# Graph layer with residual and norm: node features joined to the sums in the loop, fold by column halves behind the test

### Which function is being tuned?

```python
h = silu(silu(e @ W1 + b1) @ W2 + b2)          # e: [400000, 64]
g = sigmoid(silu(e @ G1 + g1) @ G2 + g2)
summed = segment_sum(h * g, dst, 12500)        # [12500, 64]
y = x + (x + summed)
out = (y - mean(y)) / sqrt(var(y) + 1e-5)      # over the 64 features
```

### Which lines change?

- The node features are loaded turned (64 features by 128 nodes), one block per loop body. GpSimd multiplies them by four and adds them to partitions 0 to 63 of `sums`, between the adds of the second and third chunk of a body. Centring, its sums and the addition behind the fold go away.
- The node ids are loaded per loop body, the window starts are clamped on GpSimd, and `bases` on VectorE is split into the first four chunks, before the bias preset, and the rest, in the step of chunk 1.
- The bias rows on GpSimd are taken from `bias_two`; the two loads of `bias_in` go away.
- On TensorE the fold stands in a branch right behind the test (`finish`). Each block is folded by two matmuls, of 64 nodes each, into the two column halves; the moving operand has 64 columns where it had 96. The groups go round eight PSUM banks where they went round four.
- ScalarE squares from PSUM and copies every other group to SBUF, where GpSimd multiplies it by the inverse deviation; the others VectorE multiplies straight from PSUM. The addition of epsilon is in the root's bias, and the root's table is loaded ahead of the fold.

The core of the diff:

```diff
         def folded(f):
-
-            return p_second[f // 2 % 2][:, f % 2, :, :].rearrange("p t d -> p (t d)")
-
-        def sweep(eng, chunk_work, sems, before=None, after=None, settle=None):
-
+            banks = [p[:, o, :, :].rearrange("p t d -> p (t d)") for p in p_second for o in range(2)]
+            banks += [p[:, o, :] for p in p_first for o in range(2)]
+            return banks[f % 8][:, 0:FINAL * D]
...
+            if finish:
+                with eng.If(most < 1):
+                    finish()
+                with eng.Else():
+                    work()
+                    finish()
+            else:
+                with eng.If(most > 0):
+                    work()
...
+                sp.wait_ge(x_added, j - 1)
+                load_nodes(j - 1)
+                sp.wait_ge(rel_ready, j)
+                load_dst_t(j)
...
+            def add_nodes(b):
+
+                pool.wait_ge(x_t_in, b * 16 + 16)
+                pool.tensor_tensor(x_t[:, :], x_t[:, :], fours[:, :].broadcast_to([D, P]), ALU.mult).then_inc(x_scaled, 1)
+                cols = bass.ds(b * P, P)
+                pool.wait_ge(x_scaled, b + 1)
+                pool.wait_ge(sums_added, b * (2 * BODY) + 4)
+                pool.tensor_tensor(sums[0:D, cols], sums[0:D, cols], x_t[:, :], ALU.add).then_inc(x_added, 1)
+
+            def add(b, s):
+                c = b * BODY + s
                 at = window_starts(c)
                 pool.wait_ge(sums_staged, c + 1)
                 for h in range(2):
+                    if s == 2 and h == 0:
+                        pool.wait_ge(x_added, b + 1)
                     wait(pool, sums_added, c * 2 + h)
                     pool.tensor_tensor(sums[:, bass.ds(at[h], WINDOW)], sums[:, bass.ds(at[h], WINDOW)],
                                        staged[s % 2][:, h, :], ALU.add).then_inc(sums_added, 1)
-
-            pool.wait_ge(sums_zero, 3)
+                if s == 1:
+                    add_nodes(b)
...
+            act.activation(warm[:, :], warm_rows[0:1, 0:1], ACT.Sqrt)
+            act.wait_ge(eps_ready, 1)
             for f in range(FINALS + 1):
                 if f < FINALS:
-                    act.wait_ge(y_ready, f + 1)
+                    act.wait_ge(fold_done, f + 1)
                     if f >= 2:
                         act.wait_ge(summed, f - 1)
-                    act.activation(sq[f % 2][:, :, :], x_n[:, f * FINAL:(f + 1) * FINAL, :], ACT.Square)\
+                    act.activation(sq[f % 2][:, :, :].rearrange("p b d -> p (b d)"), folded(f), ACT.Square, scale=0.125)\
                        .then_inc(squared, 1)
+                    if not is_direct(f):
+                        act.activation(y[:, f * FINAL:(f + 1) * FINAL, :].rearrange("p b d -> p (b d)"), folded(f), ACT.Copy)\
+                           .then_inc(y_copied, 1)
                 if f:
                     cols = slice((f - 1) * FINAL, f * FINAL)
-                    act.wait_ge(var_ready, f)
-                    act.activation(stat[:, 2, cols], stat[:, 1, cols], ACT.Sqrt).then_inc(std_ready, 1)
+                    act.wait_ge(summed, f)
+                    act.activation(stat[:, 1, cols], stat[:, 0, cols], ACT.Sqrt, bias=eps[:, 0:1]).then_inc(std_ready, 1)
...
-                    dve.memset(sums[:, 0:ZEROS[0]], 0.0).then_inc(sums_zero, 1)
+                    dve.memset(sums[:, 0:ZEROS[0]], 0.0).then_inc(sums_third_zero, 1)
+                    dve.wait_ge(firsts_in, 32)
+                    bases(slice(0, BODY))
                     dve.wait_ge(bias_two_in, 16)
                     dve.wait_ge(second_warm, 1)
                     preset(biased)
-                    bases()
-                    dve.wait_ge(dst_t_in[0], 16)
+                    dve.wait_ge(dst_t_in, 16)
                     dve.wait_ge(base_ready, 1)
                     relative(0)
...
+                if isinstance(j, int) and c == 1:
+                    bases(slice(BODY, CHUNKS))
...
-            def residual(f):
-                cols = slice(f * FINAL, (f + 1) * FINAL)
-                dve.wait_ge(fold_done, f + 1)
-                if f == 0:
-                    dve.wait_ge(x_centred, BLOCKS)
-                x_f = x_n[:, cols, :].rearrange("p b d -> p (b d)")
-                dve.tensor_tensor(x_f, x_f, folded(f)[:, 0:FINAL * D], ALU.add).then_inc(y_ready, 1)
-
             def variance(f):
                 cols = slice(f * FINAL, (f + 1) * FINAL)
                 dve.wait_ge(squared, f + 1)
                 dve.tensor_reduce(stat[:, 0, cols], sq[f % 2][:, :, :], AX.X, ALU.add).then_inc(summed, 1)
-                dve.wait_ge(summed, f + 1)
-                dve.tensor_scalar(stat[:, 1, cols], stat[:, 0, cols], 1.0 / D, EPS * SCALE * SCALE, ALU.mult, ALU.add)\
-                   .then_inc(var_ready, 1)
 
             def inverse(f):
                 cols = slice(f * FINAL, (f + 1) * FINAL)
                 dve.wait_ge(std_ready, f + 1)
-                dve.reciprocal(stat[:, 3, cols], stat[:, 2, cols]).then_inc(rstd_ready, 1)
-
-            for f in range(FINALS + 2):
+                dve.reciprocal(stat[:, 2, cols], stat[:, 1, cols]).then_inc(rstd_ready, 1)
+                if is_direct(f):
+                    dve.wait_ge(rstd_ready, f + 1)
+                    norm(dve, f, folded(f).rearrange("p (b d) -> p b d", d=D), direct_normed)
+
+            for f in range(FINALS + 1):
                 if f < FINALS:
-                    residual(f)
-                if 0 < f <= FINALS:
-                    variance(f - 1)
-                if f > 1:
-                    inverse(f - 2)
-            norm(dve, FINALS - 1, last_normed)
+                    variance(f)
+                if f:
+                    inverse(f - 1)
...
+            def finish():
+                pe.wait_ge(chunk_outside_ready, 1)
+                keep_warm(4)
+                pe.wait_ge(consts, 3)
+                pe.wait_ge(sums_added, HALVES)
+                pe.wait_ge(x_added, BLOCKS)
+                for f in range(FINALS):
+                    if f >= 8:
+                        pe.wait_ge(squared, f - 7)
+                        if is_direct(f - 8):
+                            pe.wait_ge(direct_normed, directs(f - 8))
+                        else:
+                            pe.wait_ge(y_copied, copies(f - 8))
+                    for b in range(FINAL):
+                        n = f * FINAL + b
+                        for o in range(2):
+                            nodes = slice(n * P + o * D, n * P + (o + 1) * D)
+                            last = pe.matmul(folded(f)[o * D:(o + 1) * D, b * D:(b + 1) * D], sums[:, nodes], fold[:, :],
+                                             start=True, stop=True, skip_group_check=True)
+                    last.then_inc(fold_done, 1)
...
-            pe.wait_ge(chunk_outside_ready, 1)
-            keep_warm(4)
-            pe.wait_ge(consts, 4)
-            pe.wait_ge(sums_added, HALVES)
-            for f in range(FINALS):
-                if f >= 4:
-                    pe.wait_ge(y_ready, f - 3)
-                for b in range(FINAL):
-                    n = f * FINAL + b
-
-                    last = pe.matmul(folded(f)[:, b * D:b * D + FOLD], sums[:, n * P:(n + 1) * P], fold[:, :],
-                                     start=True, stop=True, skip_group_check=True)
-                last.then_inc(fold_done, 1)
...
```

More of the change, by code:

```diff
@@ L23 @@
 SLOTS = 4
-NODE_LOADS = 7
-SCALE = D // 2
 ZEROS = SUM_COLS // 3, SUM_COLS * 2 // 3
@@ L30 @@
 FINALS = BLOCKS // FINAL
-FOLD = D + D // 2
+DIRECT = 2
 EPS = 1e-5
@@ L82, in build @@
         iota = sb("iota", [P, WINDOW])
-        fold = sb("fold", [P, FOLD])
+        fold = sb("fold", [P, D])
         x_in = [sb(f"x_in{s}", [P, HALF]) for s in range(SLOTS)]
@@ L107, in build @@
         sums = sb("sums", [P, SUM_COLS])
-        x_n = sb("x_n", [P, BLOCKS, D])
-        x_sum = sb("x_sum", [P, BLOCKS])
+        x_t = sb("x_t", [D, P])
+        fours = sb("fours", [D, 1])
+        y = sb("y", [P, BLOCKS, D])
         sq = [sb(f"sq{s}", [P, FINAL, D]) for s in range(2)]
-        stat = sb("stat", [P, 4, BLOCKS])
+        stat = sb("stat", [P, 3, BLOCKS])
+        eps = sb("eps", [P, 1])
         warm = sb("warm", [1, 1])
@@ L116, in build @@
         p_second = [ps(f"p_second{s}", [P, 2, 2 * TILES, D]) for s in range(2)]
-        w1_in, w2_in, b1_in, b2_in = sem("w1_in"), sem("w2_in"), sem("b1_in"), sem("b2_in")
+        w1_in, w2_in, b1_in = sem("w1_in"), sem("w2_in"), sem("b1_in")
         x_loaded = [sem(f"x_loaded{s}") for s in range(SLOTS)]
-        dst_t_in = [sem(f"dst_t_in{k}") for k in range(2)]
-        firsts_in, base_ready, starts_ready = sem("firsts_in"), sem("base_ready"), sem("starts_ready")
-        x_n_in, x_summed, x_centred = sem("x_n_in"), sem("x_summed"), sem("x_centred")
+        dst_t_in = sem("dst_t_in")
+        firsts_in, starts_in, base_ready, starts_ready = sem("firsts_in"), sem("starts_in"), sem("base_ready"), sem("starts_ready")
```

(114 more changed lines are left out.)

27 lines of the change are left out of this document (12 added, 15 removed).

### Where does the old version spend its time?

How to read it: one execution, slowest core, us unless ns; L and a number is a source line. 1 busy time by engine, 2 the same in 40 slices (tenths; PEclk the granted TensorE clock), 3 DMA queues, 4 the chain that set the end, 5 groups by cost and what they waited for, 6 DMA issues and landing times.

```text
span 995.0 us, 98251 instructions
## 1 busy us (share of the span) xinstructions
PE 973.7 (98%) x41763; PEld 754.2 (76%) x41765; DVE 864.8 (87%) x1928; ACT 833.6 (84%) x1208; POOL 294.9 (30%) x823
## 2 busy tenths in 40 slices
PE   7999999999999999999999999999999999999977
PEld 4677777777777777777777777777777777777767
DVE  6789888888988889889898898888888889888858
ACT  5788888888888888888888888888888888888844
POOL 5222232222322222222222222232222322322224
PEclk9999999999999999999999999999999999999989
DMA  6533343333333434433334343343333333333303
GB/s 218 185 111 110 106 114 106 109 113 105 112 110 107 114 106 108 113 106 114 106 107 114 106 111 110 106 114 107 109 112 105 112 109 108 114 105 110 112 2 130
DMA packets 60671, 111.40 MB, mean 112 GB/s; under 512 B 7281, under 2 KB 9457, under 8 KB 60530
## 3 DMA queue, kind: packets, MB, share of 16 engines
q1 hardware_dynamic: 59922, 111.02, 38.8%
q10 hardware_dynamic: 736, 0.20, 0.1%
HBM read 107.98 MB, written 3.21 MB: 112 GB/s over the span
## 4 chain that ended last, share of the span: by engine, by line
PE 97%; DVE 1%; issue 1%; DMA 0%; ACTq 0%; ACT 0%; DVEq 0%
PE p_second L595 37%; PE p_first L576 35%; PE p_first L607 18%; PE p_second L587 4%; PE p_second L688 2%; DMA bias_two<-b_second 0%; DVE base L453 0%; DVE p_second L374 0%; PE p_first L554 0%; ACTq L307 0%; DVE x_n L176 0%; DVE stat L530 0%; DVE msg L369 0%; DVE stat L532 0%; DVE x_n L525 0%
## 5 line engine op out<-in xcount | busy, mean ns | idle before, releaser
L281 POOL TENSOR_TENSOR sums<-sums,staged 128x48 f32 x784 | 271.7, 347 | 676.1 <-DVE staged L400 609.1
L595 PE MATMUL p_second<-w2g,hidden 64*64 64x64 f32 x25088 | 451.7, 219 | 5.6 <-issue 4.8
L595 PEld LDWEIGHTS p_second<-w2g,hidden 64*64 64x64 f32 x25088 | 439.8, 135 | 11.5 <-issue 4.9
L317 ACT ACTIVATE hidden<-p_first,b1g 128x1024 f32<-128x1024 f32 x392 | 438.8, 1119 | 3.4 <-PE p_first L576 3.3
L607 PEld LDWEIGHTS p_first<-onehot,msg 64*64 64x64 f32 x12544 | 268.8, 134 | 207.9 <-issue 192.7
L576 PE MATMUL p_first<-x_in,w1g 64*64 64x512 f32 x3136 | 424.1, 599 | 1.0 <-DMA x_in<-x_edges 0.9
L321 ACT ACTIVATE silu<-p_second 128x512 f32<-128x512 f32 x392 | 234.1, 597 | 128.2 <-PE p_second L595 103.2
L369 DVE SCALAR_TENSOR_TENSOR msg<-gate,silu 128x512 f32<-128x512 f32 x392 | 271.3, 692 | 71.4 <-ACT gate L322 64.6
L607 PE MATMUL p_first<-onehot,msg 64*64 64x48 f32 x12544 | 260.1, 217 | 2.4 <-DVE msg L369 2.1
L362 DVE TENSOR_TENSOR onehot<-iota,rel 128x384 f32<-128x384 f32 x392 | 234.2, 597 | 14.5 <-DVE rel L434 2.3
L374 DVE COPY p_second<-bias_two 128x1024 f32<-128x1024 f32 x196 | 238.6, 1217 | 2.5 <-DMA bias_two<-b_second 2.5
(11 more groups left out here) (48 smaller groups left out, 106.1 us busy)
## 6 DMA issues: line engine op xcount, KB each, us to landing
x_in<-x_edges SPq DMA_DIRECT2D x392, 256.0 KB, 2.7
x_n<-x_nodes SPq DMA_DIRECT2D x7, 448.0 KB, 4.7
out<-x_n SPq DMA_DIRECT2D x14, 224.0 KB, 1.9
dst_t<-dst_tiles SPq DMA_DIRECT2D x1, 1552.0 KB, 7.7
dst_first<-dst_firsts SPq DMA_DIRECT2D x2, 98.0 KB
w1g<-w_first ACTq DMA_DIRECT2D x1, 64.0 KB, 3.6
bias_two<-b_second ACTq DMA_DIRECT2D x1, 64.0 KB, 4.8
bias_in<-b_second ACTq DMA_DIRECT2D x2, 16.0 KB, 3.3
```

Source lines behind the costliest of these rows:

```text
L281: pool.tensor_tensor(sums[:, bass.ds(at[h], WINDOW)], sums[:, bass.ds(at[h], WINDOW)], staged[s % 2][:, h, :], ALU.add).then_inc(sums_adde ...
L317: act.activation(hidden[s % 2][:, :, :], p_first[s % 2][:, :, :], ACT.Silu, bias=b1g1[:, 0:1])\
L595: last = pe.matmul(p_second[s % 2][D * h:D * h + D, o, t, :], hidden[s % 2][rows, h, edges], w2g2[rows, :], start=False, stop=True, skip_g ...
```

### How long did it take before?

| what | us |
|---|---|
| time, median of 3 runs (lowest to highest) | 997.38 (994.78 to 999.64) |
| the profiled execution's own time | 996.54 |
| its span in the profile | 995.0 |
| TensorE matmul (PE) busy | 973.7 (98%) |
| TensorE weight load (PEld) busy | 754.2 (76%) |
| VectorE (DVE) busy | 864.8 (87%) |
| ScalarE (ACT) busy | 833.6 (84%) |
| GpSimd (POOL) busy | 294.9 (30%) |

### What happened to the run time?

Run time went down by 1.7%.

The changed kernel takes 980.64 us (median of 4 runs, 979.6 to 981.88) against 997.3 us before (median of 4): a ratio of 0.9834, 95% interval 0.9807 to 0.9861. It is faster by some 16.7 us.

The account below looks back on a forecast made before the run. TensorE was taken to set the pace in the loop, and VectorE in the new fold if the halves overlap. The sum was 997.4 - 7 (fold to store) - 1.5 (gap) - 2 (start) = 987 us, range 981 to 994 us.

Parts of the forecast that it names:

- VectorE's rate in the last stretch: Fold, fourteen groups: reduction 0.61 us, reciprocal 0.19, every second group a multiplication of at most 1.09; taken as 17.5 us in all.
- the gap behind the test: Between the test and the fold: placing the fold right behind the test should save about 1.5 of 4.33 us of issue.
- the column halves overlap: Fold on TensorE: two half-width products per block, in separate column halves, overlap as small tiles do, so TensorE stops being the limit.
- The row that the forecast read it from: Profile row of the 64x64 matmuls of L595: 219 ns each, but only 18 ns each of TensorE's time.
- The way to slower that was named: Fold: halves do not overlap, 392 passes at 0.12 us take 47 us, kernel near 1017 us; chance of slower 0.07.
- VectorE would be the next limit: Fold: with overlapping halves VectorE sets the pace, at most 1.35 us per group, 18.8 us for fourteen; 17.5 us taken.
- The stretch including the store: End of the kernel: fold, normalisation and store together shrink by some 7 us.
- ScalarE needs no more time than VectorE: Fold: ScalarE, with a square per group and a copy for half of them, should need no more than VectorE's 17.5 us.
- The early loads: Start, 20 to 30 us: loading ids and features in small turns relieves TensorE, busy only 6.21 of ten us; gain 2 us.
- The rest of `bases`: Start: most of `bases` now lands near the relieved stretch, given as the reason for counting only 2 us there.
- The loop was to give nothing: Main loop: TensorE is busy for 100.00 of 100 us; the VectorE and GpSimd changes are off its path, so nothing expected.

### Why the forecast had the direction right and the size too small

The main cause of the gain of 16.7 us is the last stretch, from the first fold matmul to the last multiplication: 27.68 us before, 16.55 us after. It needed two parts of the change at once: the fold by halves (each block of 128 nodes as two matmuls of 64 nodes, into the two column halves) and the shorter list of VectorE operations. With the fold alone put back to whole blocks the kernel took 988.7 us, with TensorE at 0.112 us for each of 196 passes; with the halves alone put into the kernel before it took 992.64 us, with VectorE at 1.33 us a group. Together they give 0.94 us a group, and 980.64 us.

The forecast of 987 us, 981 at the lowest, had the mechanism right. The steps that failed are the sizes of two of its terms: VectorE's rate in the last stretch, taken as 1.25 us a group and measured as 0.94 us, and the gap behind the test, of which 1.5 us were to go and 3.64 us went.

- That the column halves overlap was right. 110 of the half passes run in 3.38 us where nothing holds them up, 0.031 us each, so a block's four take 0.123 us where its two whole passes took 0.240 us, or 0.224 us at full clock. On overlapping halves the Trainium skill agrees (TensorEngine Tiling (Array Packing), Key Properties): different tiles can load weights and multiply in parallel. The row that the forecast read it from could not show it by itself, since records of whole blocks overlap too: 288 ns recorded, 0.12 us apart. The way to slower that was named, halves that wait for each other and a fold of 47 us, did not occur.
- That VectorE would be the next limit was right; its size was the term that missed most. The forecast took 17.5 us for fourteen groups, 1.25 us each, by adding whole durations with up to 1.09 us for the multiplication. Measured were 0.94 us, 13.2 us for fourteen. The chain of waits shows that the next VectorE instruction starts before the last one's recorded end: a reduction recorded with 0.60 us takes 0.48 to 0.53 us of the chain, a reciprocal of 0.19 us takes 0.11 us. And the multiplication from PSUM took 0.62 us; the row of 1.09 us was one that read and wrote SBUF. The stretch including the store was to shrink by 7 us and shrank by 11.13 - 1.64 = 9.5 us. How 23.57 - 17.5 = 6.1 us became 7 us the forecast did not say, and some 1.6 us of the 23.57 us were TensorE at half clock, which it did not see.
- That ScalarE needs no more time than VectorE was right, but narrowly: it was busy for 9.7 of the ten microseconds from 960 to 970 us, VectorE for 9.6.
- The gap behind the test was to shrink by 1.5 us and shrank by 3.64 us, from 4.33 to 0.69 us. With the fold put back behind the code of the second pass, which the test skips, the gap was 3.96 us. In all three traces with such a gap an instruction packet of 16 KB was fetched inside it, and TensorE started 1.4 to 1.5 us after the packet's end. The jump over that code is what cost, and the forecast had no row for how much of it would go. Only 2.0 us of the time came back in that run, since 1.5 us that the changed kernel loses behind its last multiplication went away: there an instruction packet stands among the last stores, which land after 3.0 us instead of 2.0 us. The Trainium skill (Runtime: NRT & Kernel Launch, Instruction fetch mechanics) says that a taken branch out of the pages at hand forces a fetch by DMA and that code comes in blocks of 16 KiB; the packets in the gaps agree.
- The early loads were to give 2 us, and the start was 2.9 us shorter, counted up to the 21st chunk. With node features and ids loaded in bulk again, the same point came 3.0 us later, and the kernel took 982.85 us; with the node features alone in bulk it came no later. So the ids' one large load matters, alone or together with the others. Kernels with the same early code differ by up to 1.1 us at that point, so 2 us was about right. TensorE's stops there end 1.3 to 1.6 us after an instruction packet, 22 times out of 22 in eight traces, so by all signs it waits for its code; that the packets come late because of the loads is argued, since the trace shows no moment of request.
- The rest of `bases`, 3.2 us before, was feared as a cost near the start. It was 0.45 us long in the changed kernel, for 388 columns against 392.
- The loop was to give nothing. The traces have 0.5 us less there, which is within the 0.6 us by which kernels with the same loop differ.

The sum was 10.5 us of gain; the misses are 2.5 us in the last stretch, 2.1 us at the gap, 0.9 us at the start and 0.5 us in the loop, which makes 16.5 us. Of these the last two are within the spread.

### What carries over to other kernels?

Where two engines run close behind each other in a stage, price the stage for each of them with and without its part of the change: a change to one alone ends at the other's rate, here 1.33 or 1.56 us a group against 0.94 us for both. Take a busy engine's rate from the start-to-start distances of the chain, since recorded durations overlap and their sum is too long. And look for instruction packets in the gap behind a branch and behind the last store: moving the fold's code alone changed the gap by 3.3 us here.

### What did the runs show of the hardware that was not expected?

- A pass with 128 weights cost 0.112 us with 96 moving columns at full clock and 0.213 us with 64 at half clock (0.107 us by estimate at full clock): the moving columns hardly set it. The Trainium skill puts a weight load at its columns divided by 1.2 in nanoseconds (TensorE: Matmul & The Clock Gate, LDWEIGHTS (loading the stationary operand)), which gives an estimate of 107 ns for 128 columns; the passes at full clock lie near that, those at half clock took twice as long.
- With whole blocks and 64 moving columns the granted clock was 0.50 (1.2 GHz) from 957 us on, to the end of the fold, and before it fell TensorE had been busy for 2.08 of the 4 us from 953 us at a clock of 0.87. In the changed kernel with whole blocks and 96 columns the clock stayed at 1.00 (2.4 GHz) over the fold; with the halves and 64 columns it was 1.00 from 960 to 970 us; in the kernel before, with 96 columns, it was 0.50 for the first 3.4 us of the fold and 1.00 after that. What makes the difference no run settles.
- TensorE's 22 early stops of over 0.5 us with nothing in the profile to wait for, in eight traces, and its three long gaps behind the test all ended 1.3 to 1.6 us after the end of a 16 KB instruction packet.
- The clamp of node ids on VectorE took 3.23 us for 392 columns early in the kernel before, where it ended 0.2 us after a fill of 3.60 us on GpSimd that ran beside it, and 0.45 us for 388 columns in the loop of the changed one, with no such fill beside it. Whether the fill made the first so long was not tried; beside a fill of 3.58 us in the changed kernel VectorE's copy of the biases and its product for the messages took their usual 1.22 and 0.69 us.
